# The output's base in one ScalarE pass, with GpSimd's addition taken out

## The diff under test

For units 0 to 14, ScalarE's pass over the rows becomes two: normalised rows for columns 0 to 127 only, and then, after a wait for these to be written, x_all = (1 + r) * x_all + shift over all 256 columns, in place. VectorE makes 1 + r in one more instruction of 128 x 4. GpSimd's addition for these units is gone, and the base is ready one unit earlier. The last unit is as it was.

```diff
--- before.py
+++ after.py
@@ -475,8 +475,6 @@
                 more = final is None or final + AHEAD < UNITS
                 if more:
                     scale_up(k + AHEAD)
-                if after(k, 2):
-                    add_rows(k - 2)
                 if more:
                     at_least_normal(k + AHEAD)
                 low_relations(k)
@@ -490,7 +488,6 @@
                 phase_b(k)
             for k in range(UNITS - AHEAD, UNITS):
                 phase_b(k, final=k)
-            add_rows(UNITS - 2)
             add_rows(UNITS - 1)
 
 
@@ -533,6 +530,22 @@
                     ins = act.activation(xn_all[:, UT * k + i, :], x_all[:, UT * k + i, :], ACT.Identity,
                                          scale=rstd[:, n, i:i + 1], bias=shift[:, n, i:i + 1])
                 ins.then_inc(ln_rows[n], 1)
+
+
+            def base_rows(k):
+
+                act.wait_ge(ln_shift[3], k + 1)
+                stand_alone(act, "act")
+                for i in range(UT):
+                    ins = act.activation(xn_all[:, UT * k + i, 0:OUTPUT_COL], x_all[:, UT * k + i, 0:OUTPUT_COL], ACT.Identity,
+                                         scale=rstd[:, 3, i:i + 1], bias=shift[:, 3, i:i + 1])
+                ins.then_inc(ln_rows[3], 1)
+                act.wait_ge(ln_rows[3], k + 1)
+                stand_alone(act, "act")
+                for i in range(UT):
+                    ins = act.activation(x_all[:, UT * k + i, :], x_all[:, UT * k + i, :], ACT.Identity,
+                                         scale=rstd[:, 1, i:i + 1], bias=shift[:, 3, i:i + 1])
+                ins.then_inc(base_ready, 1)
 
 
             act.wait_ge(consts_ready, 1)
@@ -655,7 +668,7 @@
                     move_xt(k + 1)
                 square_relations(k, final is None or final + AHEAD < UNITS)
                 if after(k, 1):
-                    scale_rows(3, k - 1)
+                    base_rows(k - 1)
                 if nxt2:
                     root(2, k + 2)
                 root_norm(k)
@@ -1093,6 +1106,8 @@
                     dve.scalar_tensor_tensor(out=shift[:, n], in0=mv[:, :, 0], scalar=-1.0, in1=rstd[:, n],
                                              op0=ALU.mult, op1=ALU.mult).then_inc(ln_shift[n], 1)
                 else:
+                    if n == 3:
+                        dve.tensor_scalar(rstd[:, 1], rstd[:, n], 1.0, None, ALU.add)
                     dve.tensor_tensor(shift[:, n], nmean[:], rstd[:, n], ALU.mult).then_inc(ln_shift[n], 1)
 
             def low(dst, src, high, s=None):
```

## What the kernel has to compute

```python
def _layernorm(x, axis=-1, eps=1e-05):
    m = jnp.mean(x, axis=axis, keepdims=True)
    v = jnp.var(x, axis=axis, keepdims=True)
    return (x - m) / jnp.sqrt(v + eps)

x = x + _L0_gnn_ref(_layernorm(x), adj, L0_gnn_weight, L0_gnn_bias)    # adj @ xn @ W + b
x = x + _L0_ffn_ref(_layernorm(x), L0_ffn_weight)                      # fp8-rounded rows @ W
x = x + _L1_gnn_ref(_layernorm(x), adj, L1_gnn_Wq, L1_gnn_Wk, L1_gnn_Wv)   # masked, normed q k^T, times v
x = x + _L1_ffn_ref(_layernorm(x), L1_ffn_W, L1_ffn_b)

def _L1_ffn_ref(x_bd, W, b):
    mask = (x_bd[..., 0] >= 0.5) & (x_bd[..., 1] >= 0.5)
    # nibbles: argmax over 16 columns each of columns 64 to 128; op_val: column 29
    ...                                   # a 7-layer MLP on them gives res_lo, res_hi
    out = x_bd.at[..., 128:144].add(2.0 * one_hot(res_lo, 16) * mask)
    return out.at[..., 144:160].add(2.0 * one_hot(res_hi, 16) * mask)
```

## The kernel as it stood

| | |
|---|---|
| time, median of 3 runs | 533.89 us (531.71 to 534.91) |
| time of the profiled execution | 529.19 us |
| span of the profiled execution | 527.3 us |
| TensorE matmul busy | 426.0 us (81%) |
| VectorE busy | 423.4 us (80%) |
| ScalarE busy | 333.9 us (63%) |
| GpSimd busy | 247.7 us (47%) |
| window 305 to 335 us: TensorE, VectorE, ScalarE, GpSimd busy | 29.86, 27.32, 25.40, 28.04 us of 30.00 |

### Profiler output for the unedited kernel

How to read it: one execution, slowest core, us unless ns; L and a number is a source line. 1 busy time by engine, 2 the same in 40 slices (tenths; PEclk the granted TensorE clock), 3 DMA queues, 4 the chain that set the end, 5 groups by cost and what they waited for, 6 DMA issues and landing times.

```text
span 527.3 us, 9479 instructions
## 1 busy us (share of the span) xinstructions
PE 426.0 (81%) x2652; PEld 364.8 (69%) x2652; DVE 423.4 (80%) x1123; ACT 333.9 (63%) x789; POOL 247.7 (47%) x250
## 2 busy tenths in 40 slices
PE   0879999999625599999999999999999914799940
PEld 0768777887513499998889999988988914457620
DVE  1779999999698488999999998899976689166546
ACT  1247777877631358887878888887787726267610
POOL 0242332233000577997897999998744542000000
PEclk9999999999955699999999999999999965989985
DMA  8775000000000000111101111100111110000006
GB/s 274 289 237 163 0 0 0 0 0 0 1 0 0 1 1 2 35 35 35 33 2 35 35 35 35 35 18 17 35 35 36 36 55 16 1 0 0 1 3 80
DMA packets 35811, 21.28 MB, mean 40 GB/s; under 512 B 17360, under 2 KB 35664, under 8 KB 35664
## 3 DMA queue, kind: packets, MB, share of 16 engines
q1 hardware_dynamic: 35104, 20.39, 13.2%
q10 hardware_dynamic: 688, 0.66, 0.4%
HBM read 12.66 MB, written 8.39 MB: 40 GB/s over the span
## 4 chain that ended last, share of the span: by engine, by line
PE 45%; DVE 28%; issue 13%; ACT 9%; DVEq 2%; POOL 1%; ACTq 0%; POOLq 0%
PE psum L854 7%; DVE stats L1054 5%; PE psum L843 5%; PE psum L868 5%; PE psum L833 5%; PE psum L754 4%; DVE x_all L1158 3%; PE psum L810 3%; DVE amax_u L1166 3%; PE psum L969 3%; ACT buf_n L592 2%; DVE buf_t L1231 2%; PE psum L766 2%; PE psum L943 2%; DVE buf_n L1078 1%
## 5 line engine op out<-in xcount | busy, mean ns | idle before, releaser
L467 POOL TENSOR_TENSOR rel_low<-buf_r,rel_high 128x256 fp32r<-128x256 f32 x64 | 58.7, 942 | 38.4 <-ACT rel_high L616 38.0
L406 POOL TENSOR_TENSOR x_all<-x_all,q_rows 128x1024 f32 (+1 forms) x16 | 37.6, 2352 | 72.5 <-DVE buf_w L1078 32.2
L533 ACT ACTIVATE xn_all<-x_all,shift,rstd (+1 forms) x120 | 62.2, 594 | 2.1 <-DVE shift L1096 1.8
L522 ACT ACTIVATE xn_all<-x_all,nmean (+1 forms) x120 | 59.6, 501 | 2.9 <-issue 1.4
L1054 DVE BATCH_NORM_STATS2 stats<-x_all 128x6 f32 (+1 forms) x136 | 47.4, 408 | 7.2 <-DMA x_all<-in_x 6.6
L453 POOL TENSOR_TENSOR x_all<-x_all,xn_all (+1 forms) x32 | 43.4, 1377 | 6.8 <-DVE xn_all L1078 4.4
L754 PE MATMUL psum<-adj_t,buf_n 128*128 128x256 f32 x128 | 31.8, 405 | 17.1 <-DVE buf_n L1078 17.1
L754 PEld LDWEIGHTS psum<-adj_t,buf_n 128*128 128x128 f32 x128 | 25.3, 202 | 23.1 <-issue 19.5
L592 ACT ACTIVATE buf_n<-x_all,shift,rstd 128x256 f32 (+1 forms) x60 | 31.2, 591 | 13.6 <-DVE shift L1093 13.6
L445 POOL TENSOR_TENSOR q_rows<-buf_t,buf_m 128x512 bf16<-128x512 f32 x28 | 37.4, 1356 | 1.4 <-DVE buf_t L1231 1.4
L616 ACT CAST rel_high<-buf_r 128x512 fp32r<-128x512 f32 x32 | 19.9, 621 | 26.6 <-DVE buf_r L1269 26.6
(11 more groups left out here) (225 smaller groups left out, 1325.5 us busy)
## 6 DMA issues: line engine op xcount, KB each, us to landing
x_all<-in_x SPq DMA_DIRECT2D x16, 512.0 KB, 4.5
out<-x_all SPq DMA_DIRECT2D x20, 256.0 KB, 2.4
out<-x_all SPq DMA_DIRECT2D x16, 192.0 KB, 2.4
mlp_sb<-in_mlp SPq DMA_DIRECT2D x1, 2247.5 KB, 14.2
adj_t<-in_adj_turned ACTq DMA_DIRECT2D x1, 256.0 KB, 4.3
gnn_w_sb<-in_gnn_w ACTq DMA_DIRECT2D x1, 256.0 KB, 6.4
q_t<-in_wv_turned SPq DMA_DIRECT2D x1, 256.0 KB, 8.6
ffn_w_sb<-in_ffn_w SPq DMA_DIRECT2D x1, 256.0 KB, 8.9
```

What stands on the lines that cost most here:

```text
L406: pool.tensor_tensor(unit(x_all, k), unit(x_all, k), bias_bc.unsqueeze(1).to_broadcast([P, UT, D]), ALU.add).then_inc(bias_added, 1)
L467: ins = pool.tensor_tensor(rel_t[1][:, b, m], rel_32[:, b, m], rel_t[0][:, b, m].bitcast(F32), ALU.subtract)
L522: ins = act.activation(xn_all[:, UT * k + i, :], x_all[:, UT * k + i, :], ACT.Square, bias=nmean[:, i:i + 1], accum_out=squares[:, i:i + 1])
L533: ins = act.activation(xn_all[:, UT * k + i, :], x_all[:, UT * k + i, :], ACT.Identity, scale=rstd[:, n, i:i + 1], bias=shift[:, n, i:i + 1])
```

## A guess before measuring

TensorE looked like the limit of the attention loop, with ScalarE closing a dependence loop around it. 534 us plus 25 us (24 for fourteen units, perhaps 1 for the last) gave 559, set at 558 us; range 549 to 564 us.

## Measured

Slower: a run takes 3.4% more time than it did.

| | before | after |
|---|---|---|
| time, median | 533.98 us (531.71 to 534.91, 4 runs) | 552.39 us (549.93 to 552.79, 4 runs) |
| span of the profiled execution | 527.3 us | 550.9 us |
| ScalarE busy | 333.9 us | 355.8 us |
| GpSimd busy | 247.7 us | 205.8 us |
| mean granted TensorE clock (share of full) | 0.923 | 0.923 |

The change makes the kernel slower: the ratio is 1.0342, 95% interval 1.0297 to 1.0386, some 18.4 us by the medians. GpSimd lost 42 us of busy time, ScalarE gained 22 us, and the time followed ScalarE. The two profiled executions are further apart (23.6 us) than the medians: the one before, at 529.19 us, was 4.8 us faster than its median. 2.05 us of the 23.6 us lie ahead of the first q_t copy (154.54 us before, 156.59 us after), where the change does nothing.

A forecast was written before the change was run, and what follows sets the result against it.

The forecast's parts named there:

- ScalarE's row pass holds up TensorE: In the attention loop, ScalarE closes a dependence loop around TensorE, so added row-pass time delays TensorE almost in full.
- GpSimd's addition is off the path: In the attention loop, GpSimd's removed addition is off the path: GpSimd idled 0.99 us before its low parts, awaiting ScalarE.
- The price of the passes: ScalarE's row passes: the second adds 2.07 us, the halved first saves 0.44 us; net 1.63 us, plus 0.1 us.
- About 1.73 us in each of fourteen units, 24 us: Attention loop: about 1.73 us more a unit, 24 us over fourteen units; the last unit perhaps 1 us.
- The way to no slowdown: ScalarE's idle time before its high parts, 1.55 us a unit, absorbs the added pass: about 534 us; chance within 1% 0.05.

## Looking back

### Why the prediction was partly right

The main cause: the second ScalarE pass of 2.08 us a unit stands in a loop of dependences (q_t copy, FFN and relation products on TensorE, mask on VectorE, high parts and row passes on ScalarE, next q_t copy) that sets the pace of the attention stage. With both passes and an addition kept on GpSimd the kernel took 553.95 us, 1.0403 of before; with the second pass taken out it took 535.64 us on the same chip.

**ScalarE's row pass holds up TensorE: right.** The forecast was slower by some 24 us, at 558 us in a range of 549 to 564 us; measured were 552.39 us, 18.4 us slower. ScalarE's share of the chain of waits rose from 9% to 26%, and TensorE's wait for q_t ahead of the FFN product rose from 7.3 us in 6 units to 16.2 us in 12. TensorE's waits there from 180 to 410 us (total, times, longest), before and after:

```profile
PE psum L810 <- ACT q_t L598: 7.3, 6, 1.2
```

```profile
PE psum L823 <- ACT q_t L611: 16.2, 12, 1.4
```

**GpSimd's addition is off the path: right.** With it dropped alone the time was 531.70 us, 0.9983 of before (0.9947 to 1.0018).

**The price of the passes: right.** The forecast was 1.63 us net (a second pass of 2.07 us, less 0.44 us saved by halving the first), and some 0.1 us for the wait between the passes and one more small instruction on VectorE. From the first pass to the root (std) ScalarE takes 2.10 us in a unit of the profile before that has no wait there (330.10 to 332.20 us) and 3.75 us after (328.48 to 332.23 us): 1.65 us more, 0.11 us of it between the passes. ScalarE behind the row pass of that unit before:

```profile
332.20 0.30 ACT L515 ACTIVATE std<-mv,eps 128x4 f32<-128x4 f32 x1
...
333.25 2.08 ACT L592 ACTIVATE buf_n<-x_all,shift,rstd 128x256 f32 x4 [0.69 <-DVE shift L1093]
```

**About 1.73 us in each of fourteen units, 24 us: wrong in size, and the step that failed.** It took one unit of 15.11 us for all. Between the q_t copies of units 2 and 15 the loop lost 18.06 us in 13 intervals, 12 of them with a row pass of this norm: 1.5 us for each pass. (The two profiled executions are 23.6 us apart and the medians 18.4 us, so these amounts hold for this pair.) Two errors of opposite sign lie behind that:

- Seven of the 13 intervals before were of about 16.2 us, and in six of them ScalarE was already waiting 1.15 us for VectorE's moments behind its row pass. The added pass ran in that time. Such a unit lost only 17.22 - 16.24 = 0.98 us as a rule, the last one 0.39 us; the seventh holds no row pass and lost 0.06 us. The total of this wait fell from 8.7 us in 7 waits to 1.8 us in one.
- A unit of 15.11 us lost 2.11 us, more than the forecast. Beside the 1.65 us of the passes, the stretch from root to next rows grew from 1.05 us (332.20 to 333.25) to 1.50 us (332.23 to 333.73), as VectorE's shift instruction took 0.77 us in place of 0.30 us. The slower units paid this too: 1.65 - 1.15 + 0.45 = 0.95 us, near the 0.98 us measured.

The shift, VectorE in the timeline after:

```profile
332.75 0.77 DVE L1106 SCALAR_TENSOR_TENSOR shift<-mv,rstd 128x4 f32<-128x4 f32 x1
```

GpSimd's first multiplication in the timeline after:

```profile
332.46 1.04 POOL L428 TENSOR_TENSOR buf_w<-xn_all,fscale_up 128x512 f32<-128x512 f32 x1
```

The shift starts 0.29 us behind GpSimd's multiplication and ends when that ends (333.52 and 333.50 us). Before, the same instruction started 1.48 us ahead of it, VectorE and GpSimd in the timeline before:

```profile
332.74 0.30 DVE L1093 SCALAR_TENSOR_TENSOR shift<-mv,rstd 128x4 f32<-128x4 f32 x1
...
334.22 2.05 POOL L428 TENSOR_TENSOR buf_w<-xn_all,fscale_up 128x512 f32<-128x512 f32 x2
```

The Trainium skill, page "SBUF — State Buffer", section "Who interferes with whom", says that a VectorE instruction with two SBUF inputs contends with a GpSimd instruction that reads SBUF, and that the one issued first holds the shared port for its whole length. The trace agrees: both inputs of the shift (mv and rstd) lie in SBUF, and it ends with GpSimd's instruction, after 0.77 us. With GpSimd idle, at 401.63 us after, it took 0.16 us. ScalarE's delay brings the two together, not the freed GpSimd: with the two passes and an addition kept on GpSimd the shift still took 0.77 us, with the addition alone left out 0.31 us. No run here took the collision away alone.

**The way to no slowdown, that ScalarE's idle time ahead of its high parts (the casts to rel_high) takes up the added pass: did not happen.** That wait ends with VectorE's mask, further round the same loop, and moved along with it: 1.55 us a unit before, 1.62 us after. What took up part of the cost was another wait, the one for VectorE's moments.

Left open: what makes a unit before take 16.2 or 15.1 us. The trace shows what goes with it. VectorE's hits instruction (L1291, it reads xn_all for the nibbles, and the moments come behind it) and GpSimd's q_rows instruction in a slower unit and in a faster one, before:

```profile
254.03 1.18 DVE L1291 SCALAR_TENSOR_TENSOR adj_t<-xn_all,iota_down 128x256 f32<-128x256 f32 x1
...
253.66 2.71 POOL L445 TENSOR_TENSOR q_rows<-buf_t,buf_m 128x512 bf16<-128x512 f32 x2
```

```profile
331.35 0.53 DVE L1291 SCALAR_TENSOR_TENSOR adj_t<-xn_all,iota_down 128x256 f32<-128x256 f32 x1
...
331.56 2.71 POOL L445 TENSOR_TENSOR q_rows<-buf_t,buf_m 128x512 bf16<-128x512 f32 x2
```

In the six slower units with a row pass the hits began 0.37 us behind GpSimd's instruction and took 1.18 us; in the faster ones they began 0.2 us ahead of it and took 0.53 us. That is the pattern of the shift again, but no run changed this order alone, and why it differs from unit to unit isn't shown. It also bears on the size of the loss. The times of the two kernels whose trace has both paces spread over 7 to 10 us (526.11 to 536.20 us before, 527.80 to 535.00 us with the addition left out), those of the three with one pace over 1 to 3 us. That the number of slower units differs from one execution to the next would fit, but each kernel has a single trace, so this isn't shown.

### What to carry to other kernels

Two passes on an engine that is 63% busy can cost more than an addition on another engine that is 47% busy: ask which of them closes the loop that the busiest engine waits for. Idle time absorbs an added pass when it lies between the pass and the next instruction in the same list, and when another branch ends it, one that the pass doesn't delay. A wait that depends on the pass's own delay, one turn later, only moves along. Before one unit's rows are multiplied by the number of units, compare the starts of one recurring instruction over all units: here they showed two paces, 15.1 and 16.2 us.

### What the runs showed of the hardware

A VectorE instruction on 128x4 elements took from 0.161 to 1.242 us in the changed kernel (the shift, 15 times, median 0.761 us), by what GpSimd was doing when it began: 0.16 us with GpSimd idle (at 401.63 us), 0.77 us when it began 0.29 us behind a multiplication into buf_w (at 332.75 us), 1.24 us when it began 0.04 us behind a q_rows instruction (at 179.22 us). Before the change the median was 0.306 us. So a small instruction on the path can be held up by a large one on an engine that is off it.
